# A transformer layer with attention and experts: the projections of an image pair issued half an image earlier, and the experts' weights split three within attention and five among the experts

## Chip, cores, metric

One core of a Trainium2 chip. The metric is the time of one execution on the device in microseconds (us). TensorE does the matmuls and transposes, VectorE, ScalarE and GpSimd (POOL) the rest, SyncE (SP) issues the transfers. All engines run their own instruction queue in order and wait on semaphores.

## What is computed

```python
# patch embedding of 16 images, 36 patches of 768 values each, plus a class token and 77 text tokens: 114 x 256 an image
z = layernorm(patches); z = z @ W_proj + b_proj; z = layernorm(z); z = concat([cls, z]) + pos_emb
# attention: 16 heads over a latent of 128, causal; the output is added to the tokens
c_kv = x @ W_dkv.T;  q = x @ W_dq.T @ W_uq.T
attn = softmax(causal(q_lat @ c_kv / sqrt(hs)));  y = (attn @ c_kv) through v_eff
# experts: 8 of them, 256 -> 256 -> 256, all computed for all tokens, weighted by a routing
w = routing_weights(x, Wr)             # sigmoid, zone, exp(-dist/0.1), fallback to the two largest
out = x + sum_e w_e * ((silu(x @ Wg[e]) * (x @ Wu[e])) @ Wd[e])
```

## The kernel before

**Precision.** Matrix products that need it are made in three passes of a rounded high part and a low part (`three_pass`, L86 to L90: high by high, low by high, high by low). So tiles come in pairs: ScalarE casts the high part, and VectorE or GpSimd subtracts it from the source to get the low part. `xh`/`xl` are tokens, `cdh`/`cdl` latents, `x2h`/`x2l` the tokens of the expert stage, `hh`/`hl` the hidden values, `expert_w_hi`/`expert_w_lo` the experts' weights.

**Front part.** Six patch tiles (three images each, the last one of one image) are loaded, transposed (`patch_transposes`, L1329), copied (`patches_out`, L652), multiplied (`embed`, L1339) and put to `h` by transfers (`tokens_put`, L475) after `embeddings_normalised` (ScalarE) and `embeddings` (GpSimd). Layer norm factors come from moments on VectorE, a first guess there (`seeds`), and a Newton iteration of thirteen small steps on GpSimd (`scales`).

**Attention.** 16 images in 8 pairs. For a pair: `normalised` (ScalarE), `tokens_transposed` (TensorE, into the bank `trans`), `high_x` and `low_x`, `latents` (12 matmuls), `high_latents` and `low_latents`, four `project_qk` of six matmuls each with a copy each (`qk_out`: 0 and 2 on ScalarE, 1 and 3 on VectorE), and `project_v` with `values_out`. For an image n: `scores` into the four banks of `ring`, `maximum` (VectorE, two reductions L1017), `maxima_transposed` and `maxima_out`, `transposed_scores` into the same four banks, `exponentials` (ScalarE, L736), `weighted`, `weighted_out`, `weighted_transposed`, and `divide` (VectorE, L1030 and L1033); GpSimd adds the result to `h` (L626). TensorE's loop over n is written out by hand: `scores(n+1)`, `weighted(n-1)`, something of a pair, `transposed_scores(n)`, `maxima_transposed(n+1)`, `weighted_transposed(n-1)`, something of a pair. The other engines' loops follow that order. In the odd n the pair's work is `project_v(g)` and `tokens_transposed(g+1)`, later `latents(g+1)`; in the even n `project_qk(g, 0)` and `(g, 1)`, later `(g, 2)` and `(g, 3)`, with g = n // 2 + 1. `x2_norm`, `x2_transposed`, `x2_high` and `x2_low` make the third norm's tokens for the expert stage at n = 6, 8, 10, 12; `route(0)`, `logits_back(0)` and the small steps `distances`, `in_zone`, `largest`, `combined` make the routing of images 0 to 3, and `weights_back(0)` transposes it.

**Experts.** A chunk is four images (456 columns), and there are 8 experts a chunk: n = 0 to 31. `gate_up(n)` is 24 matmuls into two ring tiles, `down(n)` 12. An expert's weights are loaded once into one staging tile `stage` (`stage_load`, L480), cast by ScalarE (`weights_high`, L740) and subtracted by GpSimd (`weights_low`, L604); the next load waits for that subtraction. `SPLITS` names the images n at which experts 0 to 4 are split; 5, 6 and 7 are split at n = 0, 2, 4 of the first chunk. `gate_up` of the first chunk waits for its expert's weights (L1618, L1619):

```python
                if c == 0:
                    pe.wait_ge(wh_ready, e + 1)
                    pe.wait_ge(wl_ready, e + 1)
```

Of the kernel before, what the change touches and what calls it, by code (L numbers as in the profile page):

```python
# [13 lines left out]
NI = 16  # L14
# [78 lines left out]
def build(nc, patches, txt, by_column, W_proj, by_row, pos_emb, first_token, attn_weights, expert_weights,  # L93
# [3 lines left out]
    with ExitStack() as ctx:  # L97
# [282 lines left out]

        def x2_cols(x, g):
            return x[g // 4][:, :, (g % 4) * TG:(g % 4 + 1) * TG]
# [37 lines left out]
        SPLITS = (4, 6, 8, 10, 12)  # L420
# [22 lines left out]
        def _(sp):  # L443
# [20 lines left out]
            for t in range(4, NTILE):  # L464
                patches_in(t)
            sp.wait_ge(cls_made, 1)
            sp.dma_start(h[0:1, :, :], cls[0:1, 2:3, :].to_broadcast([1, NI, C])).then_inc(cls_put, 16)
            text(1)
            sp.dma_start(wr_raw[:, :, :], Wr.rearrange("(k p) n -> p k n", p=128)).then_inc(wr_in, 16)
            sp.dma_start(temp[:, 0:1], temperature.partition_broadcast(128)).then_inc(wr_in, 16)  # L470

# [10 lines left out]
            tokens_put(0)  # L482
            stage_load(0)
# [5 lines left out]
            for e in range(1, 6):  # L489
                stage_load(e)  # L490
# [25 lines left out]
            for n in range(2, NE * NC):  # L516
# [4 lines left out]
                if n in (3, 5):  # L521
                    stage_load(6 if n == 3 else 7)
# [7 lines left out]
        def _(pool):  # L530
# [76 lines left out]
            for n in range(NI):  # L607
                if n in SPLITS:
                    weights_low(SPLITS.index(n))
                if n == 1:  # L610
                    scales(3)
                if n == 2:
                    embeddings(3)
                    embeddings(4)
                if n == 3:
                    scales(4)
                if n == 4:
                    embeddings(5)
# [4 lines left out]
                if n == 9:  # L623
                    scales(7)
                pool.wait_ge(y_done, n + 1)
# [5 lines left out]
            for n in range(NE * NC):  # L631
# [5 lines left out]
                if n in (0, 2, 4):  # L637
                    weights_low(5 + n // 2)
# [3 lines left out]
        def _(act):  # L642
# [63 lines left out]
            def high_x(g):  # L706
                act.wait_ge(xt_ps, g + 1)
                after(act, cd_ps, g)
                act.copy(xh[:, :, :], two_tiles(trans)).then_inc(xh_ready, 1)
# [63 lines left out]

            normalised(0)
            embeddings_normalised(1)
            high_x(0)
            patches_out(4)
            high_latents(0)
            qk_out(0, 0)
            patches_out(5)  # L780
            qk_out(0, 2)
            values_out(0)
            act.wait_ge(wr_in, 32)
# [3 lines left out]
            for n in range(NI):  # L787
                g = n // 2 + 1
                if n >= 1:
                    weighted_out(n - 1)  # L790
                if n == 0:
                    normalised(1)
                    embeddings_normalised(2)
                    exponentials(0)
                    high_x(1)
                    high_latents(1)
                if n in (6, 8, 10, 12):
                    if n in (6, 10):
                        act.wait_ge(scales_ready, 6 if n == 6 else 8)
                    x2_norm(n // 2 - 3)  # L800
                if n in SPLITS:
                    weights_high(SPLITS.index(n))
                if n == 10:
                    logits_out(0)
                if n == 13:
                    distance_exps(0)
                if n % 2 == 0:
                    if g < G:
                        qk_out(g, 0)
                    if n == 2:  # L810
                        embeddings_normalised(3)
                        embeddings_normalised(4)
                    if n == 4:
                        embeddings_normalised(5)
                    if g + 1 < G:
                        normalised(g + 1)
                else:
                    if g < G:
                        values_out(g)
                    if g + 1 < G:  # L820
                        high_x(g + 1)
                if n in (6, 8, 10, 12):
                    x2_high(n // 2 - 3)
                if n == 12:
                    inhibition_exp(0)
                if n > 0:
                    exponentials(n)
# [907 lines left out]
```

## Time and profile before

| | before |
|---|---|
| median of 3 runs | 475.26 us (475.04 to 476.95) |
| the profiled execution: its time, its span | 475.3 us, 473.6 us |
| mean granted TensorE clock | 0.961 |
| TensorE busy | 421.0 us (89%) |
| VectorE, ScalarE, GpSimd busy | 250.9, 186.8, 151.7 us |
| traffic | 22.27 MB, mean 47 GB/s |

The span reaches from the first to the last instruction; the time has some 1.7 us more around it. Granted clock 1.00 is TensorE's 2.4 GHz level, 0.5 the 1.2 GHz one, so 0.961 is a mixture. A busy share says how full an engine is, not what ends a wait.

### The profile page before, as it was taken

What the parts mean: (1) busy time and instruction counts of PE and PEld (TensorE: products, weight loads), DVE (VectorE), ACT (ScalarE), POOL (GpSimd) and SP (SyncE); (2) the same over time, 40 slices, a digit from 0 to 9 for tenths busy, and PEclk for the clock granted to TensorE, in tenths of its full rate; (3) what the DMA queues carried; (4) which work ended last, traced back from release to release, by engine and by line L of the source; (5) the groups of instructions that cost most, each with busy time, mean ns of one, the idle gap of its engine ahead of it and who ended that gap; (6) DMA issues with size and microseconds to landing.
All of it is one profiled execution on the core that took longest, in us unless ns stands there. A gap on an engine that the chain in (4) does not pass through costs nothing.

```text
span 473.6 us, 9983 instructions
## 1 busy us (share of the span) xinstructions
PE 421.0 (89%) x4029; PEld 369.9 (78%) x4029; DVE 250.9 (53%) x570; ACT 186.8 (39%) x326; POOL 151.7 (32%) x240
## 2 busy tenths in 40 slices
PE   3978679899797798879899999999999999999993
PEld 2857558688686687668799888999899999999992
DVE  2738626566665556644757732657434444353442
ACT  5322233465545545335386333732332323232230
POOL 4325100525163231213554322232332323222230
PEclk9998779899899999879999999999999999999998
DMA  7740000002021020202231020210203111021101
GB/s 203 199 128 9 11 2 3 11 12 72 1 69 34 38 68 3 69 2 63 86 84 43 20 43 24 77 37 24 42 22 79 21 39 38 24 67 33 41 1 39
DMA packets 12442, 22.27 MB, mean 47 GB/s; under 512 B 1939, under 2 KB 10559, under 8 KB 12268
## 3 DMA queue, kind: packets, MB, share of 16 engines
q1 hardware_dynamic: 12396, 21.63, 17.8%
q8 instruction: 32, 0.52, 0.5%
q14 instruction: 14, 0.11, 0.1%
HBM read 19.09 MB, written 1.93 MB: 44 GB/s over the span
## 4 chain that ended last, share of the span: by engine, by line
PE 69%; DVE 8%; issue 6%; ACT 5%; DMA 5%; POOL 4%; SPq 2%; POOLq 0%; DVEq 0%; ACTq 0%
PE ring L88 10%; PE ring L90 10%; PE ring L89 10%; PE ring L1418 5%; PE proj_a L88 4%; PE proj_a L89 4%; PE proj_a L90 4%; DMA raw<-in_attn_weights 3%; PE trans L88 3%; PE trans L90 3%; PE trans L89 3%; PE psY L1493 2%; DVE mx L1017 2%; PE psY L1339 1%; PE ring L1426 1%
## 5 line engine op out<-in xcount | busy, mean ns | idle before, releaser
L636 POOL TENSOR_TENSOR hf<-sg,wu 128x456 f32<-128x456 f32 x64 | 74.7, 1171 | 154.8 <-DVE wu L1226 113.7
L88 PE MATMUL ring<-x2h,expert_w_hi 128*128 128x456 f32 x256 | 94.5, 369 | 2.1 <-DVE wu L1226 2.1
L90 PE MATMUL ring<-x2l,expert_w_hi 128*128 128x456 f32 x256 | 94.6, 369 | 0.0
L89 PE MATMUL ring<-x2h,expert_w_lo 128*128 128x456 f32 x256 | 94.5, 369 | 0.0
L1226 DVE TENSOR_TENSOR wu<-ring,wb 128x456 f32<-128x456 f32 x64 | 40.1, 632 | 86.0 <-PE ring L90 72.1
L843 ACT ACTIVATE sg<-ring 128x456 f32<-128x456 f32 x64 | 35.4, 553 | 108.6 <-PE ring L90 108.3
L1233 DVE TENSOR_TENSOR hl<-hf,hh 128x456 fp32r<-128x456 f32 x64 | 53.2, 839 | 22.9 <-ACT hh L850 21.4
L88 PEld LDWEIGHTS ring<-x2h,expert_w_hi 128*128 128x128 f32 x256 | 48.0, 188 | 7.6 <-issue 2.5
L89 PEld LDWEIGHTS ring<-x2h,expert_w_lo 128*128 128x128 f32 x256 | 48.1, 188 | 5.0
L90 PEld LDWEIGHTS ring<-x2l,expert_w_hi 128*128 128x128 f32 x256 | 48.0, 187 | 4.8
L850 ACT CAST hh<-hf 128x456 fp32r<-128x456 f32 x64 | 36.2, 572 | 36.1 <-POOL hf L636 36.0
L626 POOL TENSOR_TENSOR h<-h,y 114x256 f32<-114x256 f32 x16 | 11.7, 732 | 112.2 <-DVE y L1033 112.2
L1017 DVE TENSOR_REDUCE mx<-ring 114x8 f32<-114x912 f32 x32 | 33.9, 1101 | 13.1 <-PE ring L1418 13.1
L1418 PE MATMUL ring<-qk 32*114 32x114 f32 x1024 | 38.7, 283 | 0.0
L736 ACT ACTIVATE probs<-ring 114x912 f32<-114x912 f32 x32 | 28.0, 927 | 23.5 <-PE ring L1418 23.5
L1418 PEld LDWEIGHTS ring<-qk 32*114 32x114 f32 x1024 | 33.4, 190 | 0.0
L604 POOL TENSOR_TENSOR expert_w_lo<-stage,expert_w_hi 128x1536 fp32r<-128x1536 f32 x8 | 27.9, 3484 | 6.2 <-ACT expert_w_hi L740 6.2
L730 ACT COPY yT<-psY 128x456 f32<-128x456 f32 x16 | 8.6, 541 | 44.2 <-PE psY L1493 44.2
L88 PE MATMUL trans<-hh,expert_w_hi 128*128 128x456 f32 x64 | 24.4, 381 | 1.2 <-DVE hl L1233 1.2
L90 PE MATMUL trans<-hl,expert_w_hi 128*128 128x456 f32 x64 | 23.7, 370 | 0.0
L90 PE MATMUL proj_a<-hl,expert_w_hi 128*128 128x456 f32 x64 | 23.6, 369 | 0.0
L89 PE MATMUL proj_a<-hh,expert_w_lo 128*128 128x456 f32 x64 | 23.6, 369 | 0.0
(231 smaller groups left out, 768.9 us busy)
## 6 DMA issues: line engine op xcount, KB each, us to landing
wb<-routing_rows SPq DMA_DIRECT2D x32, 228.0 KB, 3.2
stage<-in_expert_weights SPq DMA_DIRECT2D x8, 768.0 KB, 4.4
praw<-in_patches SPq DMA_DIRECT2D x5, 324.0 KB
out_tokens<-res SPq DMA_DIRECT2D x4, 384.0 KB
h<-in_txt SPq DMA_DIRECT2D x2, 616.0 KB
raw<-in_attn_weights SPq DMA_DIRECT2D x1, 1024.0 KB, 15.6
wproj<-in_W_proj SPq DMA_DIRECT2D x1, 768.0 KB, 8.2
h<-emb SPq DMA_DIRECT2D x16, 36.0 KB
```

The lines of the kernel that those rows point to most:

```text
L88: pe.matmul(out, whi, xhi, start=first, stop=False)
L89: pe.matmul(out, wlo, xhi, start=False, stop=False)
L90: return pe.matmul(out, whi, xlo, start=False, stop=last)
L604: pool.tensor_tensor(expert_cols(wl, e), stage[:, :], expert_cols(wh, e).bitcast(F32), ALU.subtract).then_inc(wl_ready, 1)
L636: pool.tensor_tensor(hf[m][:, :], sg[m][:, :], wu[m][:, :], ALU.mult).then_inc(hf_ready, 1)
L736: act.activation(probs[:, 2 * a:2 * a + 2, :], pair(a), ACT.Exp).then_inc(exp_done, 1)
L843: act.activation(sg[m][:, :], ring[m][:, 0:TC], ACT.Silu).then_inc(sg_ready, 1)
L850: act.copy(hh[n % 2][:, m, :], hf[m][:, :]).then_inc(hh_ready, 1)
L1017: dve.tensor_reduce(mx[:, :].rearrange("p (i x) -> p i x", x=STRIP)[:, 2 * a:2 * a + 2, 0:NB], pair(a).rearrange("p b (j k) -> p b j k", j ...
L1226: dve.tensor_tensor(wu[m][:, :], ring[m][:, 512:512 + TC], wb[n % 2][:, :], ALU.mult).then_inc(wu_ready, 1)
L1233: dve.tensor_tensor(hl[n % 2][:, m, :], hf[m][:, :], hh[n % 2][:, m, :].bitcast(F32), ALU.subtract).then_inc(hl_ready, 1)
L1418: return pe.matmul(bank(i)[0:T, j * T:(j + 1) * T], w, x, start=False, stop=(j == NB - 1), skip_group_check=True)
```

## The change

The order of the work is changed on all engines from the first embeddings to the end of attention. On SP the second text load, the last patch tile, `Wr` and the temperature come after the first `tokens_put`. `embed(4)` and `patch_transposes(5)` move ahead of pair 0's projections; pair 1 is made whole, and pair 2's tokens are transposed, before the loop over images, which now begins at n = 1. In the loop, pair p = (n+3)//2 gets its latents in the middle and `project_qk` 0 and 1 at the end of the odd n; in the even n `project_qk` 2 and 3 and `project_v` stand in the middle, and the next pair's transposes at the end. Pair 1's tokens are transposed into `proj_b` instead of `trans` (`tokens_bank`). The third norm's work moves to n = 7, 8, 11, 13, the division of the softmax goes ahead of the moments and the routing steps on VectorE, the routing steps move one image up, and `weights_back(0)` stands at the end of n = 14. Experts 0 to 2 are split at n = 4, 8, 12, and experts 3 to 7 at n = 0, 2, 3, 4, 5 of the first chunk, with their loads behind `row_in` 3 to 6.

```diff
+        def tokens_bank(g):
+            return proj_b if g == 1 else trans
...
-        SPLITS = (4, 6, 8, 10, 12)
+        SPLITS = (4, 8, 12)
+        LATE_SPLITS = (0, 2, 3, 4, 5)
...
             tokens_put(0)
+            patches_in(5)
+            text(1)
+            sp.dma_start(wr_raw[:, :, :], Wr.rearrange("(k p) n -> p k n", p=128)).then_inc(wr_in, 16)
+            sp.dma_start(temp[:, 0:1], temperature.partition_broadcast(128)).then_inc(wr_in, 16)
             stage_load(0)
...
-            for e in range(1, 6):
+            for e in range(1, 4):
                 stage_load(e)
...
-                if n in (3, 5):
-                    stage_load(6 if n == 3 else 7)
+                if n in (3, 4, 5, 6):
+                    stage_load(n + 1)
...
             def tokens_transposed(g):
                 pe.wait_ge(xn_ready, 2 * g + 2)
-                after(pe, mdiag_ready, 2 if g == 1 else 2 * g - 2)
-                if 2 * g - 4 in (6, 8, 10):
-                    pe.wait_ge(x2l_ready, g - 4)
+                if g == 1:
+                    pe.wait_ge(v_ready, 1)
+                else:
+                    after(pe, mdiag_ready, 2 * g - 2)
...
             patch_transposes(4)
             tokens_transposed(0)
+            embed(4)
             pe.wait_ge(attw_ready, 4)
             pe.wait_ge(crow_ready, 1)
             latents(0)
-            embed(4)
+            patch_transposes(5)
             for s in range(4):
                 project_qk(0, s)
-            patch_transposes(5)
             project_v(0)
             pe.wait_ge(pT_ready, NTILE)
             pe.wait_ge(z_ready, 4)
             scores(0)
+            tokens_transposed(1)
+            embed(5)
             maxima_transposed(0)
             scores(1)
+            latents(1)
             transposed_scores(0)
             maxima_transposed(1)
-            embed(5)
-            tokens_transposed(1)
-            latents(1)
             for s in range(4):
                 project_qk(1, s)
+            project_v(1)
+            tokens_transposed(2)
             for n in range(1, NI):
-                g = n // 2 + 1
                 if n + 1 < NI:
                     scores(n + 1)
                 if n == 1:
                     pe.wait_ge(z_ready, NTILE)
                 weighted(n - 1)
...
+                if n % 2 == 1:
+                    p = (n + 3) // 2
+                    if p < G:
+                        latents(p)
+                    if n == 9:
+                        route(0)
                 else:
-                    if g < G:
-                        project_v(g)
-                    if g + 1 < G:
-                        tokens_transposed(g + 1)
+                    p = (n + 2) // 2
+                    if p < G:
+                        project_qk(p, 2)
+                        project_qk(p, 3)
+                        project_v(p)
+                    if n == 8:
+                        x2_transposed(1)
                 transposed_scores(n)
                 if n + 1 < NI:
                     maxima_transposed(n + 1)
                 weighted_transposed(n - 1)
...
+                if n % 2 == 1:
+                    p = (n + 3) // 2
+                    if p < G:
+                        project_qk(p, 0)
+                        project_qk(p, 1)
+                    if n in (7, 11, 13):
+                        x2_transposed((0, 2, 3)[(7, 11, 13).index(n)])
                 else:
-                    if g + 1 < G:
-                        latents(g + 1)
-                if n == 9:
-                    route(0)
-                if n == NI - 1:
-                    weights_back(0)
+                    p = (n + 4) // 2
+                    if p < G:
+                        tokens_transposed(p)
+                    if n == 10:
+                        logits_back(0)
+                    if n == 14:
+                        weights_back(0)
```

VectorE's loop, in its changed order (the whole body, old lines left out):

```python
            for n in range(1, NI):
                if n >= 2:
                    third_moments(n - 2)
                if n == 8:
                    x2_norm(1)
                if n + 1 < NI:
                    maximum(n + 1)
                # odd n: low_latents(p), at n = 3 three token moments and seeds, at 7, 11, 13 x2_norm
                # even n: qk_out(p, 3), at 8 x2_low(1)
                if n + 1 < NI:
                    maxima_out(n + 1)
                divide(n - 1)
                # odd n: qk_out(p, 1), at 7, 11, 13 x2_low; even n: low_x(p)
                # then third_aggregates and seeds at 5 and 9, token_moments and seeds at 6, and the routing:
                # logits at 10, distances at 11, in_zone and largest at 12, largest at 13, combined at 14
```

## Rows read from the trace of the kernel before

**Rows 1.** the span by stages: window, its us, busy time of each engine (instructions), granted TensorE clock

```profile
33.00:73.40 40.40, 27.91 (x276) 22.74 (x276) 23.97 (x68) 11.65 (x22) 8.35 (x30) 0.83 0.03 6
...
73.40:211.90 138.50, 117.42 (x2371) 102.08 (x2371) 83.99 (x198) 67.85 (x106) 44.72 (x98) 0.93 0.11 33
```

**Rows 2.** the chain that ended last, in the front part

```profile
25.16 1.91 SPq L475
...
27.12 3.29 DMA h<-emb
```

**Rows 3.** TensorE's timeline up to the loop: start, us, line, operation [idle before]

```profile
55.79 0.72 PE L1476 MATMUL ring<-mdiag,keys 32*114 32x456 f32 x2 [1.60 <-DVE mx L1017]
...
59.80 3.48 PE L1339 MATMUL psY<-wg,pT 128*36 128x256 f32 x12
...
73.39 0.47 PE L1444 MATMUL ring<-keys,later 32*114 32x456 f32 x4 [0.77 <-issue]
```

**Rows 4.** ScalarE's timeline, exponentials of image 1

```profile
78.81 1.76 ACT L736 ACTIVATE probs<-ring 114x912 f32<-114x912 f32 x2 [0.99 <-PE ring L1418]
```

**Rows 5.** windows of single images, columns as in the first group

```profile
73.40:80.70 7.30, 7.30 (x163) 6.62 (x163) 4.38 (x7) 3.33 (x5) 0.00 (x0) 1.00 0.01 2
...
80.70:91.00 10.30, 8.02 (x166) 6.90 (x165) 7.03 (x18) 5.75 (x10) 5.79 (x26) 1.00 0.01 2
...
91.00:99.80 8.80, 8.75 (x167) 7.67 (x167) 4.41 (x8) 3.32 (x5) 1.45 (x2) 0.81 0.12 29
...
156.90:170.70 13.80, 9.48 (x174) 8.38 (x173) 6.05 (x12) 7.18 (x11) 3.62 (x15) 0.88 0.01 2
...
194.90:214.20 19.30, 14.33 (x265) 11.36 (x266) 10.51 (x40) 6.35 (x10) 2.21 (x3) 0.73 0.04 16
```

**Rows 6.** TensorE's timeline in attention

```profile
74.86 1.00 PE L1493 MATMUL psY<-probs,vals 114*32 114x114 f32 x32
...
77.08 0.61 PE L1476 MATMUL ring<-mdiag,keys 32*114 32x456 f32 x4
...
79.21 0.35 PE L88 MATMUL proj_a<-xh,attw_h 128*128 128x228 f32 x1
...
80.72 0.47 PE L1444 MATMUL ring<-keys,later 32*114 32x456 f32 x4
...
91.03 0.47 PE L1444 MATMUL ring<-keys,later 32*114 32x456 f32 x4 [2.00 <-ACT qk L719]
...
162.89 0.35 PE L88 MATMUL proj_b<-cdh,attw_h 128*128 128x228 f32 x1 [3.55 <-ACT lgT L756]
```

**Rows 7.** VectorE's timeline, attention and experts

```profile
75.06 2.12 DVE L1017 TENSOR_REDUCE mx<-ring 114x8 f32<-114x912 f32 x2 [1.77 <-PE ring L1418]
...
126.98 1.40 DVE L900 BATCH_NORM_STATS2 stats<-h 114x6 f32<-114x256 f32 x4
...
224.11 2.93 DVE L909 TENSOR_SCALAR newton<-mv 114x8 f32<-114x8 f32 x1
...
255.37 3.50 DVE L1097 COPY rt<-rt 114x32 f32<-114x32 f32 x1
```

**Rows 8.** all instructions on the staging tile

```profile
L740 ACT CAST expert_w_hi<-stage x8: 1453/1466/1476, 102.8 to 253.8; 128x1536 fp32r<-128x1536 f32 x8
...
L604 POOL TENSOR_TENSOR expert_w_lo<-stage,expert_w_hi x8: 3458/3481/3508, 108.4 to 255.3; 128x1536 fp32r<-128x1536 f32 x8
...
DMA to landing us min/median/max: 4.2/4.4/6.0
```

**Rows 9.** costliest groups: busy us, mean ns of one

```profile
L1233 DVE TENSOR_TENSOR hl<-hf,hh 128x456 fp32r<-128x456 f32 x64 | 53.2, 839 | 22.9 <-ACT hh L850 21.4
```

**Rows 10.** GpSimd's timeline, a subtraction among the experts

```profile
239.52 3.51 POOL L604 TENSOR_TENSOR expert_w_lo<-stage,expert_w_hi 128x1536 fp32r<-128x1536 f32 x1 [2.06 <-ACT expert_w_hi L740]
```

**Rows 11.** TensorE's timeline, first matmul of gate 7

```profile
269.73 0.45 PE L88 MATMUL ring<-x2h,expert_w_hi 128*128 128x456 f32 x1
```

**Rows 12.** VectorE's timeline, front part

```profile
11.06 0.41 DVE L976 TENSOR_TENSOR cls<-cls 1x256 f32<-1x256 f32 x1 [3.41 <-DMA cls<-in_first_token]
```

More of the change, by code:

```diff
@@ L463, in _ @@
             text(0)
-            for t in range(4, NTILE):
-                patches_in(t)
+            patches_in(4)
             sp.wait_ge(cls_made, 1)
             sp.dma_start(h[0:1, :, :], cls[0:1, 2:3, :].to_broadcast([1, NI, C])).then_inc(cls_put, 16)
-            text(1)
-            sp.dma_start(wr_raw[:, :, :], Wr.rearrange("(k p) n -> p k n", p=128)).then_inc(wr_in, 16)
-            sp.dma_start(temp[:, 0:1], temperature.partition_broadcast(128)).then_inc(wr_in, 16)
             def tokens_put(t):
@@ L708, in high_x @@
                 after(act, cd_ps, g)
[L709 removed]
+                act.copy(xh[:, :, :], two_tiles(tokens_bank(g))).then_inc(xh_ready, 1)
             def high_latents(g):
@@ L974, in _ @@
             rsqrt(TW, slice(0, 1), mv, rstd, offset, nt, False)
+            for b in range(2):
+                dve.memset(vals[b][:, :, :, HS:HS + 1], 1.0).then_inc(tiles_set, 1)
+                dve.memset(vals[b][:, :, :, HS + 1:VW], 0.0).then_inc(tiles_set, 1)
+            step.then(dve.memset(mx[:, :], 0.0))
+            for r in range(BLOCKS - 1):
+                at = NB * (r + 1)
+                dve.memset(by_strip(mx[0:STRIP * (r + 1), :])[:, :, at:at + NB], 1.0).then_inc(tiles_set, 1)
             dve.wait_ge(cls_in, 16)
@@ L1153, in _ @@
             step.then(dve.reciprocal(temp[:, 1:2], temp[:, 0:1]))
[L1154 to L1155 removed]
+            for n in range(1, NI):
                 if n >= 2:
                     third_moments(n - 2)
[L1158 to L1161 removed]
+                if n == 8:
+                    x2_norm(1)
                 if n + 1 < NI:
@@ L1193, in _ @@
-                if n == 3:
-                    tokens_in(3)
-                    token_moments(9, 12)
-                    seeds(4)
+                if n % 2 == 1:
+                    p = (n + 3) // 2
+                    if p < G:
+                        low_latents(p)
+                    if n == 3:
+                        tokens_in(3)
+                        token_moments(9, 12)
+                        seeds(4)
+                    if n in (7, 11):
+                        dve.wait_ge(scales_ready, 6 if n == 7 else 8)
+                    if n in (7, 11, 13):
+                        x2_norm((0, 2, 3)[(7, 11, 13).index(n)])
+                else:
+                    p = (n + 2) // 2
+                    if p < G:
+                        qk_out(p, 3)
+                    if n == 8:
+                        x2_low(1)
```

243 lines of the change are left out of this document (111 added, 132 removed).

## The prediction

> **What bounds the kernel now.** I read the span by stage first [rows 1], then the attention stage image by image [rows 5], then the timelines of TensorE, ScalarE and VectorE inside one of those images [rows 4, 6, 7], and last the expert stage [rows 8 to 11]. The reader is to see two different limits. From 33 to 73.4 us TensorE is busy for 27.9 of 40.4 us at a granted clock of 0.83, and from 73.4 to 211.9 for 117.4 of 138.5 us at 0.93: these two stages together leave 33.6 us idle, and what runs after the larger gaps runs at a granted clock nearer to half. Behind them the experts fill TensorE almost wholly, so a stall there costs its full length.
>
> One attention image is a loop over the same four ring banks: scores, row maxima, transposed scores, exponentials, and the next scores may start only when both exponentials are through. The image from 73.39 to 80.72 shows the loop bare [rows 3, 4, 6, 7]: scores to maxima 1.67 us (73.39 to 75.06), maxima to transposed scores 2.02 (to 77.08), those to the exponentials 1.73 (to 78.81), exponentials to the next scores 1.91 (to 80.72). The sum is 7.33, TensorE is busy for all of it (7.30 of 7.30 in the first window of [rows 5]), so nothing is to be had there. The next image takes 10.3 with 8.02 busy. At its end the last two query/key projections sit directly ahead of the scores that need their copies, and TensorE idles 2.00 us for ScalarE's copy [rows 6]. Where the third norm and the router's logits are made as well an image takes 13.8 [rows 5]; in it, up to 162.89, TensorE waits 3.55 us for the copy of those logits [rows 6].
>
> **The change, part by part.** Times are those of the profiled execution: span 473.6, time 475.3, against a median of 475.26, so the sum can be taken from either.
>
> 1. *Front part.* The second text load, the last patch tile, Wr and the temperature are issued after the first embeddings instead of before. The load that the first token moments wait for takes 3.29 us from its last issue, and one of its issues takes 1.91 where the median is 0.71 [rows 2]. Bounds: no gain, to 2.4 (1.2 of issue, 1.2 of landing). Since the fifth patch tile's copy now stands ahead of the first normalisation, I take 1.4. The next is that embedding 4 and patch transposes 5 move ahead of the projections of pair 0, so values 0 no longer wait behind a patch copy. That gives about 2 by the time scores(0) begins.
>
> 2. *From scores(0) to scores(2)*, 48.6 to 73.4 before. TensorE idled 1.60 before the first transposed scores at 55.79, ran twelve matmuls of embedding 5 in 3.48 us (after a low clock had been granted), and only then transposed pair 1, whose latents and projections followed with a wait before each [rows 3]. In the changed order pair 1's transposes (in the bank of the values) and embedding 5 fill the wait for maxima 0, latents 1 fills the wait for maxima 1, and the projections follow the transposed scores. Working the chain through with the same durations (xn 47.3 behind GpSimd's scales, transposes 49, embedding 5 to 51.7, scores 1 to 53.4, latents 1 to 54.8, transposed scores 57.2, projections 60.9 because the third and the fourth wait for copies behind the exponentials, values 1 and transposes 2 to 62.3), scores(2) begins near 62.4, and with the earlier tokens near 61.5. It was 73.4: **-12 us**, with values 1 and the transposes of pair 2 already done. Bounds: -4 (only point 1 holds, the chain through GpSimd's scales absorbs the rest) and -14.
>
> 3. *The loop over images.* All work of pair p is issued half an image earlier, and the copies get that half as slack. Odd images now carry latents and two projections, even ones two projections, the values and the transposes. In an odd image the cover of the maxima is 2.3 us against 2.15 before: 7.33 + 0.15 = 7.5. In an even one it is weighted values 0.93 (74.86 to 75.79), twelve matmuls 1.35 (0.113 each, as the latents from 79.21 to 80.72 run [rows 6]) and the values 0.8, 3.1 in all: 7.33 + 0.95 = 8.3, and behind the transposed scores about 0.9 us stays idle under the exponentials. A pair then costs 15.8 where 7.3 + 10.3 = 17.6 stood. Added to that by image: n=1 +2 (the moments of three tokens, the seeds and Wr's low part are queued on VectorE ahead of maxima 2); n=4 +0.5 (ScalarE's normalisation waits for scales that GpSimd gets late); n=7 +2.5 (four moments, 1.40 at 126.98 [rows 7], aggregates and seeds ahead of maxima 8, and the third norm's transposes at the end); n=8 +0.5; n=9 +1.2 (the router's six matmuls); n=11 +0.7; n=12 +0.5; n=13 +1. From the start of scores(15) to the end of the last exponentials there were 17.1 us, with the routing ahead of the division of the softmax on VectorE (the last window of [rows 5]). The division now goes first, but the transposed routing weights are asked of TensorE before weighted values 14, and they wait for some 2.8 us of routing steps: 16.2. The sum of the stage is 127.3 against 138.6 (73.4 to the end of the exponentials at 212.0): -11.3. The end of the exponentials also releases the routing copy, so the start of the experts moves with it, one for one.
>
>    Two prices come off. The lower clock: the windows with idle gaps of 2 us and more show 0.81 to 0.88, the last one 0.73 [rows 5]; I expect three such gaps to remain (n=1, n=7, the end) at about 1.1 each, +3.3, between 0 and 6. And GpSimd's 3.48 us subtraction of expert 2's weights [rows 8] now starts right behind image 12's exponentials, while VectorE is in its routing steps. A VectorE copy lasted 3.50 and a tensor_scalar 2.93 where such operations take about 0.2, both under that subtraction [rows 7]; the low part of the hidden values, with two inputs in SBUF, takes 0.84 us in the mean [rows 9], where its copies of the same size take 0.63. If the last routing steps are caught, maxima 14 come 3 us later: +3, between 0 and 3.5. Of the stage **-5.0** stays.
>
>    The Trainium skill (SBUF, "Who interferes with whom") says that VectorE and GpSimd share a port pair that is held for a whole instruction, also against a VectorE instruction with two SBUF inputs while GpSimd reads. The rows above agree for the copy (3.50). By the rule the +3 is certain as soon as the two overlap; without it the stage would give -8.0.
>
> 4. *Three splits in attention, five among the experts.* The two that leave attention save ScalarE 1.47 us each and GpSimd 3.48 [rows 8], part of the stalls already counted in point 3. Among the experts they now stand at n=0, 2, 3, 4, 5 through one staging tile. One handover is a load (4.4 us), a cast (1.47), a subtraction (3.48) and three hops of 0.1: 9.6 us [rows 8]. An expert beside which a third-norm transpose runs takes 7.85. The subtraction at 239.52, which ends at 243.03, becomes expert 4's [rows 10], in time for its gate at 246.1. Then the low parts of 5, 6 and 7 come at 252.6, 262.2 and 271.9, and TensorE wants them at 253.9, 261.8 and 269.7 [rows 11]: the last is 2.2 late. What lies behind: ScalarE waits in order for the load ahead of the next gate, and GpSimd's product of hidden values waits behind the subtraction; both still meet TensorE's dates. But VectorE's routing steps of images 4 to 7 at n=4 and 5 fall under the subtractions of experts 6 and 7 and can lose up to 3.5 us each time, with the up product queued behind them that frees the ring bank: gate 7 then starts near 276.1, 6.4 late. Bounds 2.2 and 6.4; the copy at 255.37 shows that such an overlap does happen, so I take **+5**.
>
> 5. The memsets of the value tiles move to a place where VectorE idled 3.41 us for a load [rows 12]; covered, and 1.3 us if not. The other moved steps of ScalarE (x2_norm and x2_high) are in the count of point 3. The changed bank adds no instruction.
>
> Sum: 475.3 - 12 - 5 + 5 = **463.3**, in round figures 463.
>
> **Rivals.** *A, nothing is caught*: no port conflicts, the clock stays high: 475.3 - 12 - 11.3 + 2.2 = 454, up to 458. For it: the gaps left are about 1 us; against: the sums of many small waits seldom come out empty. *B, the loop gives nothing*: the earlier projections only change which wait ends last, as VectorE's queue (moments, copies, divisions) comes late for the maxima in most images: 475.3 - 12 + 5 = 468, 466 to 471. For it: VectorE has 7 of its 10.3 us busy in an even image [rows 5]; against: ScalarE's and not VectorE's copies end the waits at 91.03. *C, the front gives little*, because GpSimd's scales bind: 475.3 - 4 - 5 + 5 = 471. *D, slower*: the late splits gate every expert from 4 to 7. The mechanism is VectorE shut out under each subtraction with the up products behind it, so that load, cast, subtraction and the delayed product follow one another: 9.6 + 3.5 = 13.1 against 7.85, times four, 21 us: 475.3 - 17 + 21 = 479. It decides against the change once gate 0 to gate 8 grows by more than 17 us. Against it: expert 4's weights are 3 us early, and at n=2 and 3 little of VectorE's small work lies there. That the reordering does nothing at all is excluded by the queue order of TensorE, which is in the program.
>
> **Chances.** Forecast 50%, A 19%, B 17%, C 10%, D 4%. The range leaves out D, half of C and a few of A: 454 to 471. A difference of 0.5% (2.4 us) is about what this measurement can tell from no change. Faster by more than that: the forecast, A, B and most of C, 94%; within it 3%; slower 3%.
>
> **What would show it.** Right: scores(2) near 61.5; pairs of images of about 16 us; no wait of TensorE for a query/key copy at the start of even scores; the router's logits copied without a 3.5 us wait; the last exponentials ending near 195 (212 less 17); gate 7 starting 58 to 62 us after gate 0 (it was 55.5). Wrong: scores(2) after 68; waits for maxima above 1 us in most images (B); a granted clock under 0.9 from 60 to 190; TensorE idle in all of experts 4 to 7 (D).

## The result and the profile after

The changed kernel takes 469.18 us (median of 4 runs, 468.49 to 471.19) against 475.35 (475.04 to 476.95) for the kernel before beside it: ratio 0.987, 95% interval 0.983 to 0.990. It is faster, by 6.2 us where 12.3 were forecast. Some executions fall into a slower state (1.5% or more above the fastest of the same kernel); the ratios, here and below, leave these out, the medians and spreads do not.

| | before | after |
|---|---|---|
| median | 475.35 us | 469.18 us |
| profiled execution: time, span | 475.3, 473.6 | 471.2, 469.5 |
| scores(2) start | 73.4 | 64.5 |
| scores(2) to the last exponentials' end | 138.7 | 134.35 (64.52 to 198.87) |
| last exponentials to gate 0 | 2.2 | 2.5 |
| gate 0 to gate 8 (the next chunk's first) | 64.25 | 73.0 |
| gate 8 to the end | 195.1 | 195.2 |
| granted clock | 0.961 | 0.964 |
| VectorE busy | 250.9 us | 259.6 us |

The marks are the first matmuls of each in TensorE's timeline; "gate n" is the first matmul of `gate_up(n)`. The differences of the two profiled executions are -8.9, -4.35, +0.3 and +8.75: together -4.2 of span, where the spans differ by 4.1. So attention and what leads to it gave 13 us back and the first chunk of experts took 8.75 of them. This profiled execution is also the slowest of the four.

TensorE's timeline of the changed kernel, where [rows 3] and the 91.03 row of [rows 6] were (columns: start, us, engine, line, operation, [idle before <- what ended it]; scores are L1463 here, transposed scores L1493):

```profile
10.86 5.38 PE L1333 MATMUL psY<-wproj,column 128*108 128x256 f32 x12 [2.31 <-DMA wproj<-in_W_proj]
...
57.00 0.46 PE L1493 MATMUL ring<-mdiag,keys 32*114 32x456 f32 x2
57.87 0.46 PE L1493 MATMUL ring<-mdiag,keys 32*114 32x456 f32 x2 [0.41 <-DVE mx L1036]
...
61.68 0.37 PE L88 MATMUL proj_b<-cdh,attw_h 128*128 128x228 f32 x1 [0.69 <-ACT qk L723]
...
64.52 0.47 PE L1463 MATMUL ring<-keys,later 32*114 32x456 f32 x4
...
95.12 0.38 PE L1427 MATMUL proj_b<-attw_h,cdh 128*114 128x256 f32 x1 [1.86 <-ACT qk L723]
```

The waits around transposed scores 0 and pair 1's projections are 0.41 and 0.69 us, where they were 1.60, 1.34 and 1.34, and even scores no longer wait for a copy. The first row is new: the embedding weights landed late in this execution, and TensorE began with a wait of 2.31. Another execution of the same kernel (run 8) begins at 9.29.

The windows of single images, as [rows 5]; image n here reaches from scores(n+1) to scores(n+2), the stretch of the loop's n (window, its us, busy of TensorE matmul, weight load, VectorE, ScalarE, GpSimd, granted clock, DMA share, GB/s): images 1 and 2, image 13, and the tail.

```profile
64.52:73.60 9.08, 7.95 (x169) 6.91 (x168) 6.38 (x18) 3.84 (x8) 2.88 (x14) 1.00 0.01 2
73.60:81.60 8.00, 7.62 (x166) 6.44 (x165) 4.94 (x8) 5.45 (x10) 3.73 (x14) 1.00 0.10 26
...
165.70:180.30 14.60, 8.16 (x145) 6.40 (x145) 9.19 (x19) 5.03 (x8) 4.17 (x2) 0.77 0.18 55
180.30:201.30 21.00, 12.92 (x268) 10.31 (x267) 9.55 (x30) 6.59 (x11) 2.18 (x3) 0.73 0.01 2
```

From image 1 to 12 the durations are 9.1, 8.0, 7.7, 9.9, 7.7, 8.0, 9.8, 8.4, 8.9, 8.1, 8.0, 7.7 (forecast 9.4, 8.3, 7.5, 8.8, 7.5, 8.3, 10.0, 8.8, 8.7, 8.3, 8.2, 8.8), so pairs of 15.7 to 18.2 us. Image 13 takes 14.6 where it took 6.4. How that comes about stands in three timelines of it, ScalarE's and GpSimd's first, then VectorE's, then TensorE's:

```profile
166.28 1.47 ACT L744 CAST expert_w_hi<-stage 128x1536 fp32r<-128x1536 f32 x1
167.65 0.24 ACT L770 ACTIVATE rt<-rt 114x32 f32<-114x32 f32 x1
167.78 0.23 ACT L771 ACTIVATE rt<-rt 114x32 f32<-114x32 f32 x1
```

```profile
167.84 3.44 POOL L608 TENSOR_TENSOR expert_w_lo<-stage,expert_w_hi 128x1536 fp32r<-128x1536 f32 x1 [0.88 <-ACT expert_w_hi L744]
```

```profile
168.04 3.29 DVE L1111 TENSOR_TENSOR rt<-rt 114x32 f32<-114x32 f32 x1 [1.89 <-ACT rt L771]
171.36 0.18 DVE L1112 TENSOR_REDUCE rs<-rt 114x4 f32<-114x32 f32 x1
...
173.63 2.10 DVE L1036 TENSOR_REDUCE mx<-ring 114x8 f32<-114x912 f32 x2
```

```profile
174.86 0.72 PE L1493 MATMUL ring<-mdiag,keys 32*114 32x456 f32 x2 [5.95 <-DVE mx L1036]
...
176.64 1.92 PE L1437 MATMUL ring<-qk 32*114 32x114 f32 x30
...
192.27 0.37 PE L1569 MATMUL proj_a<-ident,rt 114*32 114x114 f32 x1 [4.05 <-DVE rt L1131]
...
198.92 1.00 PE L1510 MATMUL psY<-probs,vals 114*32 114x114 f32 x32 [1.30 <-ACT probs L740]
...
201.33 0.73 PE L88 MATMUL ring<-x2h,expert_w_hi 128*128 128x456 f32 x1
```

ScalarE casts expert 2's weights before it makes the routing's exponentials of distance (L770, L771), so VectorE waits 1.89 us for them; by then GpSimd's subtraction has begun, and a first routing step on 32 columns takes 3.29 us. It ends at 171.33, the subtraction at 171.28. The maxima (L1036) are queued behind ten such steps, TensorE idles 5.95 us and then runs its next 30 matmuls in 1.92 us, where 30 took 1.03 at 180.92. The 4.05 at 192.27 is the wait of the transposed weights for the last routing step. The 3.55 us wait for the router's logits of [rows 6] is gone.

Among the experts two more routing steps are caught in this way. (A third caught step, a tensor_scalar of 2.94 us at 212.31, was there before the change too, 2.93 at 224.11 in [rows 7]. In VectorE's queue the up product for which TensorE waits 2.1 us ahead of gate 2, before and after alike, stands behind it; whether that wait would go with the catch was not tested.) GpSimd's and VectorE's timelines of the changed kernel (GpSimd as [rows 10]):

```profile
237.29 3.49 POOL L608 TENSOR_TENSOR expert_w_lo<-stage,expert_w_hi 128x1536 fp32r<-128x1536 f32 x1 [3.36 <-ACT expert_w_hi L744]
...
246.82 3.50 POOL L608 TENSOR_TENSOR expert_w_lo<-stage,expert_w_hi 128x1536 fp32r<-128x1536 f32 x1 [3.20 <-ACT expert_w_hi L744]
...
256.09 3.50 POOL L608 TENSOR_TENSOR expert_w_lo<-stage,expert_w_hi 128x1536 fp32r<-128x1536 f32 x1 [2.40 <-ACT expert_w_hi L744]
```

```profile
246.61 0.19 DVE L1123 TENSOR_REDUCE rs<-rt 114x4 f32<-114x32 f32 x1
246.83 3.54 DVE L1124 TENSOR_TENSOR rt<-rt,rs 114x32 f32<-114x32 f32 x1
...
250.63 1.17 DVE L1244 TENSOR_TENSOR wu<-ring,wb 128x456 f32<-128x456 f32 x2
...
255.77 0.19 DVE L1124 TENSOR_TENSOR rt<-rt,rs 114x32 f32<-114x32 f32 x1
...
256.22 3.42 DVE L1135 TENSOR_TENSOR rt<-rt 114x32 f32<-114x32 f32 x1
...
262.19 1.17 DVE L1244 TENSOR_TENSOR wu<-ring,wb 128x456 f32<-128x456 f32 x2
```

The same step (L1124) takes 3.54 us under the subtraction and 0.19 outside it. The rule that the prediction cites from the Trainium skill (SBUF, "Who interferes with whom") is borne out in its part on two SBUF inputs too: both caught steps are tensor_tensor on SBUF tiles, and each ends within 0.1 us of the subtraction beside it. Behind the routing steps stand the up products (L1244) that free the ring. The kernel before had one such catch too, 3.50 us at 255.37 [rows 7], and it cost nothing: it began 1.4 us after gate 5, and gate 6 followed 7.85 us after gate 5 all the same. The catch at 246.83 begins 4.6 us after gate 5. TensorE, with the answer to [rows 11] in its last group:

```profile
251.41 0.45 PE L88 MATMUL ring<-x2h,expert_w_hi 128*128 128x456 f32 x1 [1.19 <-DVE wu L1244]
...
262.32 0.37 PE L1569 MATMUL psY<-ident,rt 114*32 114x114 f32 x1 [2.82 <-DVE rt L1131]
262.97 0.72 PE L88 MATMUL ring<-x2h,expert_w_hi 128*128 128x456 f32 x1 [0.27 <-DVE wu L1244]
...
264.24 0.58 PE L88 MATMUL ring<-x2h,expert_w_hi 128*128 128x456 f32 x1
```

Of the wait of 3.1 us ahead of gate 7, TensorE spends 2.82 at the transpose of the new routing weights (L1569), for VectorE's last routing step, and 0.27 for the up product that stands behind that step. Gate 7 starts at 262.97, 61.6 us after gate 0 (55.5 before), and its matmuls run at 0.58 us instead of 0.37 until 267.66. Where the 8.75 us lie is seen in the windows from one gate to the next, of the changed kernel for gates 0 to 2, 6 to 7 and 7 to 8:

```profile
201.30:218.50 17.20, 15.08 (x69) 13.30 (x67) 10.86 (x30) 5.57 (x9) 6.59 (x5) 0.93 0.18 42
...
251.40:263.00 11.60, 8.50 (x42) 7.19 (x42) 9.85 (x25) 4.06 (x6) 5.84 (x4) 0.95 0.24 84
263.00:274.30 11.30, 11.30 (x42) 10.09 (x43) 4.80 (x8) 3.87 (x8) 4.59 (x4) 0.75 0.13 44
```

The first two gates take 17.2 us (16.1 before, at a granted clock of 1.00): 1.1 of low clock, brought along from the end of attention. Gates 2 to 5 take 23.7 us as before. Gate 5 to 6 takes 9.2 (7.9 before), with the wait of 1.19; gate 6 to 7 takes 11.6 (7.9), VectorE busy for 9.85 of it; gate 7 to 8 takes 11.3 (8.8) with TensorE busy throughout at a clock of 0.75. That is 1.1 + 1.3 + 3.7 + 2.6 = 8.7.

### The profile page after: what moved, and what is told of

Same layout as the page of the kernel before. It is cut to its first block, busy times and chain, and to the rows that moved or that the text cites. A ratio compares the mean times of both kernels' runs of the same rounds, so it can differ in the third digit from the quotient of the medians.

```text
span 469.5 us, 9982 instructions
## 1 busy us (share of the span) xinstructions
PE 420.6 (90%) x4029; PEld 366.6 (78%) x4029; DVE 259.6 (55%) x570; ACT 187.0 (40%) x326; POOL 152.3 (32%) x240
## 4 chain that ended last, share of the span: by engine, by line
PE 74%; DVE 12%; ACT 4%; issue 3%; POOL 3%; DMA 2%; POOLq 0%; SPq 0%; DVEq 0%; ACTq 0%
PE ring L88 10%; PE ring L89 10%; PE ring L90 10%; PE ring L1437 5%; PE proj_a L88 4%; PE proj_a L90 3%; PE proj_a L89 3%; PE trans L88 3%; PE trans L90 2%; PE trans L89 2%; PE psY L1510 2%; DVE mx L1036 2%; PE ring L1357 2%; DMA wproj<-in_W_proj 2%; PE psY L1357 1%
## 5 line engine op out<-in xcount | busy, mean ns | idle before, releaser
L88 PE MATMUL ring<-x2h,expert_w_hi 128*128 128x456 f32 x256 | 96.3, 376 | 3.6 <-DVE wu L1244 3.6
L89 PE MATMUL ring<-x2h,expert_w_lo 128*128 128x456 f32 x256 | 96.0, 375 | 0.0
L90 PE MATMUL ring<-x2l,expert_w_hi 128*128 128x456 f32 x256 | 96.0, 375 | 0.0
L1244 DVE TENSOR_TENSOR wu<-ring,wb 128x456 f32<-128x456 f32 x64 | 40.1, 632 | 89.3 <-PE ring L90 78.4
L88 PEld LDWEIGHTS ring<-x2h,expert_w_hi 128*128 128x128 f32 x256 | 49.3, 192 | 9.7 <-issue 4.5
L89 PEld LDWEIGHTS ring<-x2h,expert_w_lo 128*128 128x128 f32 x256 | 49.1, 192 | 5.1
L90 PEld LDWEIGHTS ring<-x2l,expert_w_hi 128*128 128x128 f32 x256 | 49.0, 191 | 5.0
L1437 PE MATMUL ring<-qk 32*114 32x114 f32 x1024 | 37.3, 276 | 0.0
L1036 DVE TENSOR_REDUCE mx<-ring 114x8 f32<-114x912 f32 x32 | 33.8, 1098 | 2.7 <-PE ring L1437 2.6
L1437 PEld LDWEIGHTS ring<-qk 32*114 32x114 f32 x1024 | 32.0, 183 | 0.0
L90 PE MATMUL trans<-hl,expert_w_hi 128*128 128x456 f32 x64 | 23.7, 370 | 0.0
L89 PE MATMUL trans<-hh,expert_w_lo 128*128 128x456 f32 x64 | 23.5, 368 | 0.0
```

The source lines that it names most:

```text
L88: pe.matmul(out, whi, xhi, start=first, stop=False)
L89: pe.matmul(out, wlo, xhi, start=False, stop=False)
L90: return pe.matmul(out, whi, xlo, start=False, stop=last)
L1036: dve.tensor_reduce(mx[:, :].rearrange("p (i x) -> p i x", x=STRIP)[:, 2 * a:2 * a + 2, 0:NB], pair(a).rearrange("p b (j k) -> p b j k", j ...
L1244: dve.tensor_tensor(wu[m][:, :], ring[m][:, 512:512 + TC], wb[n % 2][:, :], ALU.mult).then_inc(wu_ready, 1)
L1437: return pe.matmul(bank(i)[0:T, j * T:(j + 1) * T], w, x, start=False, stop=(j == NB - 1), skip_group_check=True)
```

## The experiments

Each is the changed kernel with one edit, but for the second (the kernel before with one), the sixth (three edits together) and the eighth (none). Runs 1 to 4 share eleven runs of the kernel before (median 477.5, 471.4 to 481.0), runs 5 to 8 another eleven (476.2, 470.7 to 481.9). Each experiment has six runs; ratios are to the kernel before beside it, and where the time lies is read by the same marks as above.

**1. The new order with the old splits.**

```diff
-        SPLITS = (4, 8, 12)
-        LATE_SPLITS = (0, 2, 3, 4, 5)
+        SPLITS = (4, 6, 8, 10, 12)
+        LATE_SPLITS = (0, 2, 4)
...
-            for e in range(1, 4):
+            for e in range(1, 6):
                 stage_load(e)
...
-                    weights_low(3 + LATE_SPLITS.index(n))
+                    weights_low(5 + LATE_SPLITS.index(n))
```

> The changed order with the old placing of the splits (experts 0 to 4 within attention at n = 4, 6, 8, 10, 12; experts 5, 6, 7 at n = 0, 2, 4 of the first chunk). Theory S (the late splits cost the experts their stalls): gate 0 to gate 8 falls from 73.0 us in the changed kernel to 64 to 66 (it was 64.3 before the change), while attention pays up to 2 us more for two further splits; about 462 to 464 us. Rival (the expert stage only slowed because TensorE came out of attention at a lower clock): gate 0 to gate 8 stays above 70 and the time stays at 468 to 470.

Measured 460.85 us (459.49 to 461.30), ratio 0.968 (0.963 to 0.973), 1 us better than the 462 to 464 expected. Gate 0 to gate 8 takes 64.3 us again, so theory S holds and its rival falls. Image 13 is still long (15.0), since the split at n = 12 is in both, and scores(2) to the last exponentials takes 137.3, against 135.8 in run 8, the changed kernel itself: the two splits taken out of attention were worth about 1.5 us there and cost 6.8 behind it (71.1 in run 8 less 64.3). Run 8 is the mildest case: in the other five traces with late splits and all routing steps (the profile after, runs 2, 3, 4 and 7) gate 0 to gate 8 is 72.9 to 73.1, 8.7 more. The reordering, with the splits left where they were, is worth 3.2% of 477.5, 15 us.

**2. The new splits with the old order.**

```diff
-        SPLITS = (4, 6, 8, 10, 12)
+        SPLITS = (4, 8, 12)
+        LATE_SPLITS = (0, 2, 3, 4, 5)
```

(with the loads, casts and subtractions that go with them, as in the change)

> The kernel before with the new placing of the splits alone (three within attention at n = 4, 8, 12, five at n = 0, 2, 3, 4, 5). Theory S: gate 0 to gate 8 grows from 64.3 to 71 to 73 us, attention gains 1 to 2 us from two splits less, so about 480 to 482 us, slower than before. Rival (the late splits are harmless by themselves and only hurt together with the new order): 474 to 476.

Measured 483.0 us (478.7 to 486.7), ratio 1.013 (1.005 to 1.020): the splits alone make the kernel slower. Its profiled execution is the slowest of the six (486.67 us), so only the place of the time is taken from it: gate 0 to gate 8 is 72.9, of which 1.5 is low clock from gate 2 to gate 3 and not the splits, and VectorE's timeline again has two steps under a subtraction, 3.38 and 3.38 us at 262.66 and 271.90.

**3. The third split at n = 10 instead of 12.**

```diff
-        SPLITS = (4, 8, 12)
+        SPLITS = (4, 8, 10)
```

> The changed kernel with expert 2 split at n = 10 instead of n = 12. Theory P (GpSimd's subtraction of expert 2 shut VectorE's first routing step of image 12 out for 3.3 us, maxima 14 came late, TensorE idled 5.95 us and the clock fell): the image from scores(14) to scores(15) falls from 14.6 us to about 9, and the time by 5 to 6 us to 463 to 464. Rival (VectorE had waited 1.9 us for ScalarE's distance exponentials, and these are late anyway because of the table and the order): it falls to 12 at best, and the time by 2 to 3.

Measured 463.43 us (459.62 to 465.36), ratio 0.973 (0.966 to 0.980). Image 13 takes 8.8 us instead of 14.6. TensorE's and VectorE's timelines, the two rows that answer to the 5.95 wait and the 3.29 step:

```profile
170.22 0.46 PE L1493 MATMUL ring<-mdiag,keys 32*114 32x456 f32 x2 [1.61 <-DVE mx L1036]
```

```profile
166.36 0.32 DVE L1111 TENSOR_TENSOR rt<-rt 114x32 f32<-114x32 f32 x1 [0.54 <-ACT rt L771]
```

Both come from moving one split by two images: VectorE waits 1.35 us less and the step is 3.0 shorter, together the 4.3 by which TensorE's wait shrinks. The rest of the 5.8 is the clock. The median lies 4.7 us under run 8 and 5.7 under the changed kernel's first median; in this profiled execution image 7 takes 11.4 us, at a granted clock of 0.85, against 9.8.

**4. The transposed routing weights asked for last.**

```diff
                     if n == 10:
                         logits_back(0)
-                    if n == 14:
-                        weights_back(0)
+                if n == NI - 1:
+                    weights_back(0)
```

> The changed kernel with the transpose of the first routing weights put back to the end of n = 15. Theory W (at the end of n = 14 TensorE stood 4.05 us before weighted values 14, waiting for VectorE's routing steps): that wait goes, scores(15) to the end of the last exponentials falls from 18.4 to 14 to 15 us, the time by 3 to 4 us to 465 to 466. Rival (the routing weights then reach the broadcast rows later, and the first up product waits for them instead): the expert stage starts earlier but its first product waits, and the time stays within 1 us of 469.

Measured 465.42 us (463.29 to 465.71), ratio 0.977 (0.972 to 0.982). The 4.05 us wait is gone, and scores(15) to the last exponentials takes 15.1 us (18.5 in the changed kernel). The first up product does wait for the broadcast rows now, as the rival has it, but starts 3.9 us after gate 0, where it started 4.0 after it, so that this costs nothing. The rows in its place:

```profile
186.88 1.75 PE L1510 MATMUL psY<-probs,vals 114*32 114x114 f32 x32 [0.90 <-DVE y L1052]
...
193.22 0.99 PE L1510 MATMUL psY<-probs,vals 114*32 114x114 f32 x32 [1.20 <-ACT probs L740]
```

**5. The routing steps of images 4 to 7 left out.** In `in_zone(1)`, `largest(1, …)` and `combined(1)` of the expert stage nothing is computed but one reduction that releases what waits: the routing weights of images 4 to 7 are not made.

```diff
-                if n == 4:
-                    in_zone(1)
-                    largest(1, 8)
                 if n == 5:
-                    largest(1, 9)
-                    combined(1)
+                    dve.wait_ge(route_exp, 6)
+                    normalise_last(1)
```

> The changed kernel with VectorE's routing steps of images 4 to 7 at n = 4 and n = 5 of the expert stage left out; of them only one sum over the experts stays, which releases the transpose (so the weights of those images are not normalised). Everything else, the five late splits and their staging tile too, is as changed. Theory L (the expert stage lost its time because these steps were shut out under GpSimd's subtractions of experts 6 and 7, and the up products queued behind them): gate 0 to gate 7 falls from 61.6 us to 57 to 58, where only the handover of the staging tile is late (2 us), and gate 0 to gate 8 to 66 to 67; the time falls by 5 to 7 us against the changed kernel of the same call. Rival H (the chain load, cast, subtraction through one staging tile sets the pace): gate 0 to gate 7 stays at 60 or more and the time falls by less than 2 us.

Measured 462.95 us (462.37 to 463.99), ratio 0.976 (0.972 to 0.981): 5.2 us under run 8. Gate 0 to gate 7 is 57.8 and to gate 8 66.6, against 64.25 before. TensorE's and GpSimd's rows at that place:

```profile
258.36 0.45 PE L88 MATMUL ring<-x2h,expert_w_hi 128*128 128x456 f32 x1 [0.95 <-issue]
```

```profile
254.78 3.48 POOL L608 TENSOR_TENSOR expert_w_lo<-stage,expert_w_hi 128x1536 fp32r<-128x1536 f32 x1 [3.60 <-ACT expert_w_hi L744]
```

Gate 7 starts as expert 7's low part ends (258.26), 0.95 late: gates 6 to 7 take 9.1 us, 1.2 more than before, and that is what the handover of the one staging tile costs. The other 1.2 of the 2.4 that stay lie at gates 0 to 2 again (17.2 us). All else, 4.5 us against run 8 and 6.4 against the profile after, goes with the steps left out. Run 5 takes away what these steps last by themselves (about 6 us of VectorE's time) together with the two catches (3.54 and 3.42), so by itself it does not tell the two apart. Run 1 does: there the same steps stand at the same experts, one of them caught, and every gate from the third on follows its predecessor after 7.8 to 8.8 us as before. VectorE's row of that catch in run 1, 1.4 us behind gate 5:

```profile
241.34 3.50 DVE L1116 COPY rt<-rt 114x32 f32<-114x32 f32 x1
```

So it is neither the steps nor one catch as such. What is left is the second catch and where the late subtractions put both, with TensorE's low clock behind; these two were not tested apart. Theory L holds and rival H falls.

**6. Old number of splits, the last one at n = 14, and the weights last** (what runs 1, 3 and 4 point to; the loads, casts and subtractions follow as in run 1).

```diff
+        SPLITS = (4, 6, 8, 10, 14)
+        LATE_SPLITS = (0, 2, 4)
...
+                if n == NI - 1:
+                    weights_back(0)
```

> The new order with five splits in attention, at n = 4, 6, 8, 10 and 14 instead of 12, three among the experts, and the transpose of the first routing weights at the end of n = 15. If the three costs found are independent, it is as far below the five-split version (460.9 us) as the split at ten and the late transpose together gave: 6 + 3 us, so 451 to 454 us, with scores(14) to scores(15) at 9 us, gate 0 to gate 8 at 64 to 66. Rival (the subtraction at n = 14 only moves the shut-out onto the last routing steps, and TensorE waits for them instead): 456 to 459.

Measured 455.12 us (451.04 to 456.59), ratio 0.959 (0.953 to 0.965): faster than both kernels, 13 us below run 8. Its windows, from scores(2) to the last exponentials and from gate 0 to gate 8:

```profile
59.30:187.00 127.70, 114.74 (x2362) 98.02 (x2361) 86.76 (x198) 68.06 (x107) 45.38 (x98) 0.95 0.10 30
190.40:255.60 65.20, 63.08 (x312) 56.57 (x310) 42.32 (x101) 32.69 (x54) 29.80 (x20) 0.98 0.23 61
```

Image 13 takes 10.0, where 9 were expected. The split at n = 14 still catches a routing step, but no maxima are left behind it, and the transposed weights wait 1.01 us. VectorE's row of the catch:

```profile
182.09 3.30 DVE L1131 TENSOR_TENSOR rt<-rt,rs 114x32 f32<-114x32 f32 x1
```

The median lies between the 451 to 454 of the theory and the 456 to 459 of its rival, and both show: the gain over run 1 is 5.7 us where 7 to 10 were expected, and what the rival names does happen, though the wait it costs is 1.01 us.

**7. The old order of the late loads.**

```diff
             patches_in(4)
+            patches_in(5)
...
+            text(1)
+            sp.dma_start(wr_raw[:, :, :], Wr.rearrange("(k p) n -> p k n", p=128)).then_inc(wr_in, 16)
+            sp.dma_start(temp[:, 0:1], temperature.partition_broadcast(128)).then_inc(wr_in, 16)
             def tokens_put(t):
...
             tokens_put(0)
-            patches_in(5)
-            text(1)
```

(with the two issues behind `text(1)` there)

> The changed kernel with the last patch tile, the second text load, Wr and the temperature issued where they were before the change. Theory F (the first embeddings' transfer lands earlier when these stand behind it): the first transposes of tokens come 1 to 2 us later, scores(2) too, and the time is 1 to 2 us above the changed kernel of the same call. Rival (the copy of the fifth patch tile or the chain of the norm sets that date anyway): within 0.5 us.

Measured 468.95 us (467.64 to 470.12), ratio 0.989 (0.984 to 0.993), 0.8 us above run 8: between the two bands, and inside the spread of either. The traces decide. From the first embedding to the first transposes of tokens pass 24.6 us here (8.99 to 33.56) and 24.8 in run 8 (9.29 to 34.05), and scores(2) starts at 60.42 here and at 60.91 in run 8. The chain that ended last has, in run 8, the copy of the fifth patch tile right ahead of the first normalisation, and here the transfer of the embeddings in its place:

```profile
32.31 0.70 ACT pT L656
33.01 1.00 ACT xn L650 x2
```

```profile
24.42 3.89 DMA h<-emb
...
32.41 1.09 ACT xn L650 x2
```

In run 8 the first moments of the tokens do start 0.75 us earlier (27.75 against 28.50), but the normalisation cannot use it, since ScalarE makes that copy first. The theory of a gain from the loads falls, and its rival stands.

**8. The changed kernel once more**, as the other end of runs 5 to 7.

> The changed kernel itself once more, as the yardstick of this call. In the profile of the changed kernel scores(2) began at 64.5 us, in three variants of it that alter nothing before that point at 60.8 to 61.1. Theory (that profile caught late loads): here too 61 to 62, the span 466 to 467, the ratio to the kernel before 0.98 to 0.99. Rival (64.5 is what the changed kernel does): 64 and more.

Measured 468.17 us (464.85 to 469.09), ratio 0.986 (0.981 to 0.991). TensorE's timeline of it at the two places where the profile after had moved:

```profile
9.29 3.29 PE L1333 MATMUL psY<-wproj,column 128*108 128x256 f32 x7 [0.72 <-DMA wproj<-in_W_proj]
...
60.91 0.47 PE L1463 MATMUL ring<-keys,later 32*114 32x456 f32 x4
```

The embedding starts 1.6 us earlier and scores(2) 3.6 earlier. The other 2.0 are the first embedding's twelve matmuls (5.02 us here, 5.38 in the profile after) and those of embedding 4 (2.75 here, 4.4 there, from 36.43 to 40.87, at a granted clock of 0.66 between 36 and 41 us). The other differences from the kernel before are -2.9 (135.8 from scores(2) to the last exponentials, image 4 taking 11.4 instead of 9.9), +0.3 and +6.9 (gate 0 to gate 8 in 71.1); with -12.5 they give -8.2, which is this run's own 467.1 against 475.3.

## Why the prediction came out at half the gain

The sign held, and so did the mechanisms but that of the loads; the amount did not: -12.3 forecast, -6.2 measured, 469.18 inside the range. The step that failed is the size of point 4, +5 for the late splits: the experts' first chunk grew by 8.7 us in five of six traces and by 6.9 in the sixth, since the price of the wait left out the low clock behind it. The median lies nearer to rival B's 468 than to the forecast's 463, but not by B's mechanism, as the last bullet says.

- **Point 2, the front (-12).** Right: scores(2) starts at 60.9 in run 8 and between 59.3 and 63.6 in the seven runs with the new order; 61.5 was forecast. In the profile after it is 64.5: 1.6 us of it is the late weights of 10.86, and 2.0 the longer matmuls of the first embedding and of embedding 4, the latter at a low clock (run 8).
- **Point 1, the load order (1.4 of the 12).** Wrong: no gain (run 7). The copy of the fifth patch tile, which point 1 names and prices at 1.0 of the 2.4, takes up all of it. The reordered matmuls carry the whole.
- **Point 3, the loop (-5.0).** Its sum came out near, -4.35 in the profile after and -2.9 in run 8, but by errors that cancel. Images 1 to 12 took 101.2 us against 102.6 in the forecast and another 2.2 for the low clock expected at n = 1 and n = 7, which did not come, while image 13 and the tail took 33.1 against 28.8 (8.5 + 3 and 16.2 + 1.1). The end is where it was wrong in size. The catch under the subtraction at n = 12 came as priced in kind but cost about 6 us against 3, because ScalarE's exponentials of distance were also queued behind the cast, and the clock fell behind the gap. The wait for the routing weights at n = 14 was 4.05 us against 2.8. The three gaps of low clock that I expected at n = 1, n = 7 and the end came at n = 13 and twice in the tail, in run 8 at n = 4 as well.
- **Point 4, the splits (+5, between 2.2 and 6.4).** This is the term that missed: gate 0 to gate 8 grew by 8.75 us in the profile and by 6.9 in run 8, and run 1, without it, stands at a ratio of 0.968 where the changed kernel has 0.987 and, in run 8, 0.986. The parts are as described: handovers of 9.5 and 9.3 us (237.29 to 246.82 to 256.09), the low parts of 5, 6 and 7 done at 240.8, 250.3 and 259.6 (252.6, 262.2 and 271.9 less the 12.9 by which gate 0 is earlier: 239.7, 249.3 and 259.0), caught steps at n = 4 and 5, the up product behind. What the term left out is what follows a wait. By run 5 the handover is 1.2 us and the caught steps with the clock behind them 4.5 to 6.4; 1.1 is low clock at gate 0, which belongs to the end of attention and not to the splits. I priced gate 7's start, 6.4 late at most, and it was 6.1 late; then its matmuls ran at 0.58 us instead of 0.37 and gate 8 lost 2.6 us more. A bound on a stall did not bound the stage: less the low clock at gates 0 to 3 (1.1 to 1.6 us), five traces show 7.1 to 7.6, above the bound of 6.4, and run 8 shows 5.8.
- **Point 5, the memsets (0).** Right. They lie in the idle time of [rows 12], and what follows starts at 11.05 as before, on VectorE's timeline of the changed kernel:

```profile
7.78 0.46 DVE L989 MEMSET vals<- 114x480 f32 x1
...
11.05 0.41 DVE L995 TENSOR_TENSOR cls<-cls 1x256 f32<-1x256 f32 x1 [1.95 <-DMA cls<-in_first_token]
```

- **Rivals.** A needed no catch and no fall of the clock; the catch occurred three times (n = 12, and n = 4 and 5 among the experts), the low clock behind two of them. B fell: up to image 12 no wait for maxima is above 1 us in the profile after, and the loop without its catch (run 3) gives 131.8 from scores(2) to the last exponentials against 138.7. That the measured time is near B's is chance: the loop gave 2.9 to 4.4 of the 5.0 forecast, and the splits took back more. C fell with run 8. D's mechanism was there but ran twice, not four times, 8.75 us and not 21; under the old order it is enough for a slower kernel (run 2).

## What to carry over

A long GpSimd instruction on a tensor beside a run of small VectorE steps should be placed by what is queued behind those steps: the same subtraction cost about 6 us at n = 12, where row maxima stood behind, and at n = 14, where none did, a wait of 1.0 us and at most the 1 to 4 us by which run 6 missed its forecast. A catch of 3.5 us early in an expert cost nothing, and one that began 3 us later in it was followed by a gate 1.3 us late. Price a stall of TensorE with the stretch behind it: 3.1 us of waiting before gate 7 were followed by 2.6 us of low clock. A change made of two parts deserves two sums: here one part gave 15 us and the other took back 6 to 8.

## What was not expected of the hardware

- After the 5.95 us gap 30 matmuls took 1.92 us instead of 1.03, and after the gap of 2.82 at 262.32 the expert's matmuls took 0.58 us instead of 0.37 for 4.7 us. After the gap of 1.86 at 95.12 the clock stayed at 1.00 in the profile after, and after 1.89 at the same place in run 8 it did not: image 4 shows 1.00 and 0.85, 9.9 and 11.4 us. Of the eight traces with the new order two are like the first (the profile after and run 5, the two in which embedding 4 ran at a low clock) and six like run 8. The windows of image 4, of the profile after and of run 8:

```profile
89.30:99.10 9.80, 7.56 (x164) 6.35 (x163) 5.47 (x11) 4.77 (x9) 4.46 (x15) 1.00 0.02 5
```

and

```profile
85.70:97.00 11.30, 9.08 (x164) 7.62 (x163) 5.50 (x11) 4.91 (x9) 4.49 (x15) 0.85 0.02 5
```

- TensorE waits 2.1 us ahead of gate 2 in every run (2.11 before, 2.12 in run 3); the clock behind it stayed at 1.00 in seven of the ten traces and fell in runs 2, 3 and 7, where gate 2 to gate 3 took 9.6 us instead of 8.0. Those that came out of attention at a low clock (17.0 to 17.2 us for the first two gates instead of 16.0 to 16.1) are all among the seven. The window of run 3:

```profile
211.00:220.50 9.50, 9.50 (x40) 8.31 (x41) 5.19 (x9) 4.01 (x8) 4.57 (x4) 0.82 0.36 128
```

- The first large load lands at different times in executions of one kernel: the first embedding started at 10.86 in the profile after and at 9.29 in run 8.
